# Last head pair of an attention: where the even output parts stand, and last tokens' values times Wo for both rows in one product

**Trace summary.** The page is one execution under the profiler, slowest core; times in us unless marked ns, Lnnn a source line. Parts: engine busy times, 40 slices in busy tenths (PEclk is TensorE's granted clock), DMA queues, the critical chain, the costliest instruction groups (busy, mean ns, idle before and its releaser), DMA issues. The chain is left out here.

```text
span 1980.9 us, 32624 instructions
## 1 busy us (share of the span) xinstructions
PE 1798.7 (91%) x13272; PEld 1265.8 (64%) x13272; DVE 996.1 (50%) x1518; ACT 1025.9 (52%) x1395; POOL 669.1 (34%) x331
## 2 busy tenths in 40 slices
PE   6889999999899999999999675869999999666999
PEld 2567777777677777777766444448446644444887
DVE  3576666666766757666640354247003400374665
ACT  1245555555555555555531332126998799334443
POOL 2007666575555757566663121012000100100000
PEclk9899999999999999999988788889999899877999
DMA  5450000000303000000030200024653555201220
GB/s 194 119 207 7 6 15 3 17 7 9 99 1 130 20 6 17 6 17 1 1 85 1 64 0 1 19 64 121 137 102 70 102 97 97 86 1 33 95 91 18
DMA packets 80804, 107.38 MB, mean 54 GB/s; under 512 B 22088, under 2 KB 63792, under 8 KB 76560
## 3 DMA queue, kind: packets, MB, share of 16 engines
q1 hardware_dynamic: 78160, 103.75, 19.9%
q10 hardware_dynamic: 2496, 1.54, 0.3%
HBM read 62.77 MB, written 21.50 MB: 43 GB/s over the span
## 5 line engine op out<-in xcount | busy, mean ns | idle before, releaser
L793 POOL TENSOR_TENSOR sums<-sums,probs 128x1024 f32<-128x1024 f32 x224 | 533.0, 2379 | 315.7 <-ACT probs L830 299.1
L894 DVE TENSOR_REDUCE part_max<-psum_banks 128x2 f32<-128x1024 f32 (+1 forms) x256 | 312.6, 1224 | 130.6 <-PE psum_banks L1075 128.6
L830 ACT ACTIVATE probs<-psum_banks 128x1024 f32<-128x1024 f32 x240 | 233.5, 1021 | 117.4 <-PE psum_banks L1125 116.9
L2519 ACT ACTIVATE probs<-psum_banks,k_inv_norm 128x1024 f32<-128x1024 f32 x256 | 257.9, 1212 | 2.7 <-PE psum_banks L2534 2.6
L885 DVE TENSOR_TENSOR keys<-psum_banks,keys 64x512 fp32r<-64x512 f32 x256 | 176.2, 688 | 156.0 <-ACT keys L806 151.8
L1139 PE MATMUL psum_banks<-probs,values 128*64 128x256 f32 x2048 | 251.2, 388 | 0.0
L806 ACT ACTIVATE keys<-psum_banks 64x512 fp32r<-64x512 f32 x256 | 151.6, 592 | 173.5 <-PE psum_banks L1043 169.8
L1139 PEld LDWEIGHTS psum_banks<-probs,values 128*64 128x64 f32 x2048 | 136.8, 138 | 87.2 <-issue 31.2
L2546 PE MATMUL psum_banks<-probs,values 128*32 128x256 f32 x2048 | 166.3, 398 | 2.3 <-ACT probs L2519 2.3
L813 ACT ACTIVATE values<-psum_banks 128x512 f32<-128x512 f32 x128 | 76.7, 599 | 171.8 <-PE psum_banks L1062 171.8
L1107 PEld LDWEIGHTS psum_banks<-q_hi,keys 128*128 128x128 f32 x1024 | 142.6, 194 | 13.3 <-issue 2.0
(11 more groups left out here) (432 smaller groups left out, 2886.3 us busy)
## 6 DMA issues: line engine op xcount, KB each, us to landing
k_pairs<-keys SPq DMA_DIRECT2D x192, 128.0 KB, 4.2
c_parts<-ctx_parts SPq DMA_DIRECT2D x48, 256.0 KB, 4.3
wk_pair<-wkv_parts SPq DMA_DIRECT2D x16, 256.0 KB, 2.9
wv_quad<-wkv_parts SPq DMA_DIRECT2D x8, 512.0 KB, 3.7
ctx_parts<-cA_hi SPq DMA_DIRECT2D x2, 2048.0 KB, 11.1
ctx_parts<-cA_lo SPq DMA_DIRECT2D x2, 2048.0 KB, 13.0
ctx_parts<-cB SPq DMA_DIRECT2D x2, 2048.0 KB, 17.7
w_gate_up<-in_L_ffn_gate_proj_w SPq DMA_DIRECT2D x8, 512.0 KB, 3.8
```

The lines of the kernel that those rows point to most:

```text
L793: pool.tensor_tensor(sums[:, :, :, :], probs[:, 0, :, :, :] if step == 1 else sums[:, :, :, :], probs[:, step % SLOTS, :, :, :], ALU.add). ...
L830: act.activation(probs[:, step % SLOTS, :, :, :], scores, ACT.Exp, scale=SCALE0).then_inc(p_ready, 1)
L894: dve.tensor_reduce(part_max[:, :, i, c], psum[:, bank:bank + 2, 0:width], AX, ALU.max).then_inc(m_read, 1)
L2519: act.activation(probs[:, step % PROB_SLOTS, :, :], psum[:, bank:bank + 2, :].rearrange("p t (a q) -> p (t a) q", q=L), ACT.Exp, scale=inv ...
```

**Timings so far.**

| | us |
|---|---|
| median of three runs | 1972.55 |
| profiled execution, its own time | 1982.63 |
| its span | 1980.9 |
| PE busy / DVE busy / ACT busy / POOL busy | 1798.7 / 996.1 / 1025.9 / 669.1 |
| mean granted TensorE clock, share of full speed | 0.943 |
| double steps 120 to 127, from part 0 (1016.99) to the denominators (1099.62) | 82.63 |

**Computes.**

```python
org_ctx = context[:, :end, :]          # all but the last IPA_TOKENS = 4
ipa_ctx = context[:, end:, :]
k_in = org_ctx @ Wk + _lora(org_ctx, k_down, k_up, k_alpha)
v_in = org_ctx @ Wv + _lora(org_ctx, v_down, v_up, v_alpha)
out = _attention(q_in, k_in, v_in)
ipa_k = ipa_ctx @ Wk_ipa
ipa_v = ipa_ctx @ Wv_ipa
out_ipa = _attention(q_in, ipa_k, ipa_v)
out = out + IPA_SCALE * out_ipa
return out @ Wo + bo + _lora(out, o_down, o_up, o_alpha)
```

**Patch.** Three edits. The even output part moves from the head of the double step to the place between the scores (with the first maxima, of which the last unit has none) and the weighing. Part 8 makes both batch rows at once: 128 columns of `vT` as the stationary operand, 8 products for 16; its result is 128 partitions of 256 columns, row 1 in the upper 64, and ScalarE's copy has that shape. For this the last tokens' probabilities of row 1 must lie in the upper 64 partitions as well: `p_ipaT` has 128 rows, is made by products with the identity that write the upper or the lower half, in place of transposes, and is copied in two pieces.

```diff
                 for t in range(TT):
-                    done = pe.transpose(psum[0:HK, 5, t * P:(t + 1) * P],
-                                        e[:, t * H0:(t + 1) * H0, :].rearrange("p h k -> p (h k)"), core.ident[:, :])
+                    b = t // (TT // B)
+                    done = pe.matmul(psum[b * HK:(b + 1) * HK, 5, t * P:(t + 1) * P],
+                                     e[:, t * H0:(t + 1) * H0, :].rearrange("p h k -> p (h k)"), core.ident[:, :],
+                                     start=True, stop=True, tile_position=(0, b * HK))
...
-                dve.tensor_copy(p_ipaT[:, :], psum[0:HK, 5, :])
+                for b in range(B):
+                    dve.tensor_copy(p_ipaT[b * HK:(b + 1) * HK, b * L:(b + 1) * L], psum[b * HK:(b + 1) * HK, 5, b * L:(b + 1) * L])
...
-    s.vw = right("v_ipa_times_wo", [H0 * IPA, B, D])
+    s.vw = right("v_ipa_times_wo", [B * H0 * IPA, D])
...
-                        act.activation(o.vw[:, :, :], psum[0:H0 * IPA, 0, :].rearrange("p (b n) -> p b n", b=B),
-                                       ACT.Copy).then_inc(o_kept, 1)
+                        act.activation(o.vw[:, :], psum[:, 0, 0:D], ACT.Copy).then_inc(o_kept, 1)
...
-                        for bb in range(B):
-                            for j in range(PAIRS):
-                                at = (j * B + bb) * H0 * IPA
-                                last = pe.matmul(psum[0:H0 * IPA, 0, bb * D:(bb + 1) * D], o.vT[:, at:at + H0 * IPA],
-                                                 o.wo[:, j, :], start=j == 0, stop=j == PAIRS - 1)
+                        for j in range(PAIRS):
+                            at = j * B * H0 * IPA
+                            last = pe.matmul(psum[:, 0, 0:D], o.vT[:, at:at + B * H0 * IPA], o.wo[:, j, :],
+                                             start=j == 0, stop=j == PAIRS - 1)
...
-                        pe.matmul(out, p_ipaT[:, tt * P:(tt + 1) * P], o.vw[:, tt // 2, :], start=tt % 2 == 0, stop=False)
+                        own = slice(tt // 2 * H0 * IPA, (tt // 2 + 1) * H0 * IPA)
+                        pe.matmul(out, p_ipaT[own, tt * P:(tt + 1) * P], o.vw[own, :], start=tt % 2 == 0, stop=False)
...
-                    if g >= END - TWOS:
-                        output_part(2 * (g % TWOS))
                     for step in next_two:
                         begin_scores(step // STEPS, step % STEPS)
...
                     for piece in top[g][:1]:
                         prepare(piece)
+                    if g >= END - TWOS:
+                        output_part(2 * (g % TWOS))
```

More of the change, by code:

```diff
@@ L1248, in l0_cross_attention @@
     qT = core.sbuf(keep, "qT", [P, PAIRS, T])
-    p_ipaT = core.sbuf(keep, "p_ipaT", [H0 * IPA, T])
+    p_ipaT = core.sbuf(keep, "p_ipaT", [B * H0 * IPA, T])
     w_parts = core.nc.dram_tensor("wkv_parts", (2, P, SPLITS, ID0), F32, kind="Internal").ap()
```

**After the run.** The kernel now needs 1.0% less time.

The changed kernel takes 1956.54 us, the median of four runs (1954.12 to 1957.98), against 1972.58 us for the kernel before in the same comparison: 16.0 us less; the ratio is 0.9899, with an interval of 0.9877 to 0.9920 (the medians alone give 0.9919). The forecast was 1954.8 us in a range of 1950.8 to 1962.8.

A forecast was written before the change was run, and what follows sets the result against it. TensorE bounds the last head pair, held back by waits and low clock. 62.0 us of work plus 2.8 us for clock replaces 82.63 us, 17.8 us less: 1972.55 - 17.8 = 1954.8 us, range 1950.8 to 1962.8.

The forecast's parts named there:

- The sum of the stage: Last head pair, double steps 120 to 127: 62.0 us of full-clock work plus 2.8 us for low clock, 64.8 us.
- The waits: TensorE's waits in the last head pair, for VectorE's copies and GpSimd's last sum: 7.4 us, to go.
- My chain for VectorE ahead of part 2: VectorE's copies, inversion and scaling end at 1024.7, TensorE's covering work at 1024.8; 0 to 0.5 us of wait stays.
- the cover: At the stage's end, 7.5 us of TensorE work hides GpSimd's last sum, ending 6.93 us after the last scores.
- The clock: TensorE's low clock in the last head pair: 23.7 us before, one stretch of 6.8 us expected after, costing 2.8 us.
- the first three falls: TensorE's clock drops ahead of part 7, low for 6.8, 6.8 and 3.3 us, expected to go with the waits.
- rival A: Small parts take the clock down regardless of waits; only waits and half of part 8 go: 11.1 us, 1961.5 us; 20%.
- Part 7's fall: Clock drop at the end of part 7's 16 thin products, expected to stay 6.8 us and cost 2.8 us.
- B: No clock fall at all, as dense scores follow part 7: 20.6 us gained, 1952.0 us; 14%.
- C: Waits return ahead of part 2 and at the end, with another clock fall: 14.0 us gained, 1958.6 us; 10%.
- E: Plain runs have neither the waits nor the falls of the profiled one: gain 0 to 4 us, about 1970.5; 3%.
- D: Dense small parts keep the clock low through the whole stage: 22.8 us slower, 1995.3 us; 3%.

The follow-up runs named there:

- the pair of experiments: Kernel before with only the even parts moved, part 8 in its old form: stage 67.03 us; beside it the full changed kernel: stage 63.78 us.
- the merge alone: Against the kernel before, part 8 in 8 products and the probabilities in two halves, even parts left at the head: 1968.57 us, ratio 0.9977.
- the third experiment: Against the changed kernel, parts 0 to 8 back at the head of their double steps, only parts 10 and 12 between scores and weighing: 1964.56 us.
- the move alone: Against the kernel before, only the even parts moved between scores and weighing, part 8 and probabilities as before: 1963.04 us, ratio 0.995.
- three of its variants: Changed kernel with part 7 split in two (1955.8 us), with part 12 moved behind the denominators (1950.6 us), and with both (1954.9 us).
- the last comparison: Changed kernel unchanged, timed again on the chip of the variants that move part 12: 1956.19 us, ratio 0.9913.

**Why the prediction was right, and where it was not.**

**The sum of the stage.** 64.8 us forecast from part 0's old place; measured 63.2 (1013.99 to 1077.19). The 1.6 us are small overestimates: a pair of scores took 2.28 us (1013.99 to 1016.27), not 2.36; part 0 took 0.54, part 1 0.37 and part 2 1.06 us (1021.31 to 1022.37), for which I took 0.61, 0.61 and 1.13, since I priced them by their busy time, whose end overlaps the next start.

**The waits.** All went. My chain for VectorE ahead of part 2 was wrong in the safe direction: the scaling of the unit before took 0.42 us where the earlier trace rows has 1.67, so the copy of part 1 was done at 1020.34, 1 us ahead of part 2:

```profile
1016.92 0.68 DVE L945 COPY o_downT<-psum_banks 32x512 f32<-32x512 f32 x1 [0.85 <-PE psum_banks L1168]
1017.53 1.76 DVE L927 RECIPROCAL raw_out<-raw_out 128x64 f32<-128x64 f32 x4
1019.33 0.42 DVE L931 TENSOR_TENSOR qT<-raw_out 128x256 f32<-128x256 f32 x1
1019.67 0.67 DVE L945 COPY o_downT<-psum_banks 32x512 f32<-32x512 f32 x1
```

GpSimd's sums at that time, the kernel before first:

```profile
1020.36 4.83 POOL L793 TENSOR_TENSOR sums<-sums,probs 128x1024 f32<-128x1024 f32 x2 [0.81 <-ACT probs L830]
```

```profile
1017.02 9.99 POOL L796 TENSOR_TENSOR sums<-sums,probs 128x1024 f32<-128x1024 f32 x4 [0.47 <-ACT probs L833]
```

Before, the scaling began at 1021.33, 0.96 us into a sum, and ended 0.28 us behind it. This holds for all 16 scalings of either trace: the long ones (1.67 to 1.82 us, eight before, seven after) each began 0.84 to 0.96 us into a sum and ended 0.28 us behind its end; the others took 0.42 to 0.43 us and began with no sum running, but for the one at 1019.33, which began when a sum was all but over. The eleven other traces show the same. So the scaling's length goes by where it falls against GpSimd's sums. The move made it start 1 us later behind the denominators (5.92 us for 4.92), which is the delay that I had counted as a cost, and that took it off the sum. That it waits for the sum is the plain reading, which no run was made to test.

At the end GpSimd's last sum was done at 1076.96 (1075.69 + 1.27), 0.2 us before the denominators at 1077.19: the cover, which I had put at 7.5 us against 6.9, held, barely.

**Part 8.** 3.7 us was forecast for it at full clock; the pair of experiments, 67.03 and 63.78 us, puts the halving at 3.2 us.

**The clock.** This is the term that came out by luck of offsetting errors. Beside 7.4 us of waits and 3.7 of part 8, my 17.8 us left 6.7 us for the clock; against the mean of four traces it gave 4.6, and part of that came back through terms that I had too small or not at all. I laid each of the first three falls on a wait. What the traces show: with the waits present, the clock fell ahead of part 7 three times, twice and three times in the first three traces of the kernel before, twice in the merge alone, and not at all in the fourth trace of before and in the third experiment, with the same waits ahead of part 7. With the waits gone and the same small parts kept, it fell there in none of seven traces (three of the changed kernel, one of the move alone, three of its variants). So rival A is out, and the waits do not suffice for a fall. That they are what is needed is not shown: the move took away the waits and also parted the small parts, of which each odd one had stood right ahead of the next even one, and no run here did one without the other.

One wait has no small part beside it, that of 3.3 us for GpSimd's last sum. In each of the five traces that have it (four of before and the merge alone) the clock was down by its end, and the denominators took 1.11 or 1.12 us; in the eight without it they ran at full clock, in 0.60 us. That is the 0.9 us behind the last mark: from there to the next block's first transfer it is 7.46 or 7.47 us in all four traces of before, and 6.51 to 6.61 in the three of the changed kernel. My sum did not have this term.

What the clock gives is not a fixed term but varies: low clock of 7.7 to 24.3 us, 16.9 in the mean, becomes 6.8. At 0.46 us each that is 4.6 us in the mean, 8 us against the trace that I had. With 7.6 us of waits (7.4 and the 0.16 ahead of part 9) and 3.2 of part 8 the sum is 15.4 us of the 16.0 by which the stage's means differ; the 0.9 us behind the stage makes it 16.9. The plain runs gave 16.0 us, and 17.1 in the last comparison, and can't tell these apart.

The Trainium skill, "TensorE: Matmul & The Clock Gate", section "The HAM clock gate (the "warmup" mystery)", says that the activity monitor's window is free-running and does not restart with the kernel. By that rule, one kernel can fall differently from one execution to the next; the four traces of the kernel before, with 24.3, 14.4, 21.0 and 7.7 us, agree with it, but no run here shows that this is the cause. The rule on idle gaps in the same page of the Trainium skill, section "HAM oscillation — how this bites in real kernels", which the prediction weighed, does not cover these falls: they came behind gaps of 1.54 us and less, though not every time.

**Part 7's fall** stayed, as forecast: 6.8 us low, which costs 3.1 us by the slope, for 2.8 forecast. It is in all thirteen traces, with or without a wait behind it. That rules out B. No wait came back, which rules out C, and the kernel before has the waits in its ordinary executions too (1969.5 to 1973.2 us for the last three traces), which rules out E. D would have made it slower.

**From one trace to the median.** I took 17.8 us off the median unchanged, reckoning the waits and falls to be those of every execution. This is the step that failed in part: the stage of my trace was 3.4 us longer than the mean of four. The error of the forecast, 1.7 us, is smaller only because the stage came out shorter than my sum.

**The turned probabilities** cost nothing: the eight records took 0.67 us busy, and TensorE's idle time behind them fell from 0.95 to 0.92 us. VectorE's two copies took 0.85 us for 0.67 and used up its 0.28 us of idle time ahead of the next one.

```profile
87.73 0.67 PE L458 MATMUL psum_banks<-ident,e_ipa 128*64 128x128 f32 x8 [0.22 <-DVE e_ipa L510]
...
89.31 1.06 PE L570 MATMUL psum_banks<-ident,ctx_tok_b 128*128 128x128 f32 x8 [0.92 <-DVE cB L472]
...
90.57 0.85 DVE L516 COPY p_ipaT<-psum_banks 64x256 f32<-64x256 f32 x2
```

**What to carry to other kernels.**

Where small steps pass one scratch buffer back and forth between two engines, put the dense main work between each step and the next that needs the buffer; look at both sides of a step, and at who becomes late when a step moves behind the work. Price waits, instructions and clock apart, and count the clock's part over several traces: here the same kernel had 8 to 24 us of low clock in one stage. When such a stage is dense, look once more at the idle time just behind it: here one remaining part filled a wait of 3.1 us.

**What was new about the hardware.**

A TensorE that is busy in the records can still lose its clock: 16 products of 8 columns in 5.1 to 5.5 us brought the low level in eleven traces of eleven, from 1.1 us before their end to 0.3 us behind it, for 6.8 us in ten and 3.4 us in one, also with dense scores directly behind, and the same products in two halves did it in two of two. A stage with waits of 0.8 to 3.3 us had 7.7 to 24.3 us of low clock from one execution to the next, while without them its length repeated to 0.01 us in three traces. And the same VectorE scaling took 0.42 us with no GpSimd sum running, but 1.67 to 1.82 us where it began 0.84 to 0.96 us into one, and then it ended 0.28 us behind that sum's end, in all thirteen traces.
